# Summing over partitions with ones-matmuls: four tiles of 128 rows and 32 columns, or eight of 64 rows and 32 columns

## The diff under test

The sum of a half uses eight matmuls on tiles of 64 rows and 32 columns: the upper and the lower 64 partitions each have four column tiles and accumulate into their own bank of `rps`. Each tile yields two sums rather than four, so sixteen halves, not eight, share the pair of banks, and the whole pair is copied and stored at the end of a group; the next group begins after both copies. There are nine groups, the last of eight halves. The matrices of ones change to fit, and so does the host's reordering of the sums (left out here). T is as before.

```diff
-PLACES = 8
+PLACES = 16
...
-BANKS = len(HALVES) // PLACES
+GROUPS_OF_SUMS = -(-len(HALVES) // PLACES)
...
-        ones_quad = sb("ones_quad", [128, 60])
-        ones_pair = sb("ones_pair", [128, 60])
+        ones_quad = sb("ones_quad", [128, 62])
+        ones_pair = sb("ones_pair", [128, 62])
...
-            def store(bank):
-                buf = bank % 2
-                act.wait_ge(half_summed, PLACES * (bank + 1))
-                if bank >= 2:
-
-                    act.wait_ge(sums_stored[buf], 16 * (bank // 2))
-                nc.scalar.activation(sums[:, buf, :], rps[:, buf, :], ACT.Copy).then_inc(sums_copied, 1)
-                act.wait_ge(sums_copied, bank + 1)
-                act.dma_start(out[bank], sums[:, buf, :]).then_inc(sums_stored[buf], 16)
+            def store(group):
+
+                act.wait_ge(half_summed, min(PLACES * (group + 1), len(HALVES)))
+                for row in range(2):
+                    if group:
+
+                        act.wait_ge(sums_stored[row], 16 * group)
+                    nc.scalar.activation(sums[:, row, :], rps[:, row, :], ACT.Copy).then_inc(sums_copied, 1)
+                    act.wait_ge(sums_copied, 2 * group + row + 1)
+                    act.dma_start(out[group, row], sums[:, row, :]).then_inc(sums_stored[row], 16)
...
             for q in range(4):
-                nc.gpsimd.memset(ones_quad[32 * q:32 * q + 32, 28 + q:29 + q], 1.0).then_inc(ones_ready, 1)
+                nc.gpsimd.memset(ones_quad[32 * q:32 * q + 32, 30 + q % 2:31 + q % 2], 1.0).then_inc(ones_ready, 1)
             pool.wait_ge(ones_ready, 4)
-            for q in range(2):
-                nc.gpsimd.memset(ones_pair[64 * q:64 * q + 64, 28 + q:29 + q], 1.0).then_inc(ones_ready, 1)
-            pool.wait_ge(ones_ready, 6)
+            nc.gpsimd.memset(ones_pair[:, 30:31], 1.0).then_inc(ones_ready, 1)
+            pool.wait_ge(ones_ready, 5)
...
-                bank, place = m // PLACES, m % PLACES
-                if place == 0 and bank >= 2:
-
-                    pe.wait_ge(sums_copied, bank - 1)
+                group, place = m // PLACES, m % PLACES
+                if place == 0 and group:
+
+                    pe.wait_ge(sums_copied, 2 * group)
...
-                for q in range(4):
-                    last = nc.tensor.matmul(rps[32 * q:32 * q + 32, bank % 2, :],
-                                            ones[:, 28 - 4 * place:60 - 4 * place],
-                                            prod[:, m % PBUF, 0, q // 2, q % 2, :],
-                                            start=place == 0, stop=place == PLACES - 1)
+                end = place == PLACES - 1 or m == len(HALVES) - 1
+                for row in range(2):
+                    for q in range(4):
+                        last = nc.tensor.matmul(rps[32 * q:32 * q + 32, row, :],
+                                                ones[E * row:E * row + E, 30 - 2 * place:62 - 2 * place],
+                                                prod[E * row:E * row + E, m % PBUF, 0, q // 2, q % 2, :],
+                                                start=place == 0, stop=end)
                 last.then_inc(half_summed, 1)
```

More of the change, by code:

```diff
@@ L211, in _ @@
             act.dma_start(mult[:, 0, :, HB:], xm[0, :, :, HB:]).then_inc(mult_loaded[0][1], 16)
[L212 to L215, removed]
+            for group in range(GROUPS_OF_SUMS):
+                store(group)
+            for row in range(2):
+                act.wait_ge(sums_stored[row], 16 * GROUPS_OF_SUMS)
         @block.gpsimd
@@ L292, in sum_half @@
                     ones = ones_pair
-                for q in range(4):
-                    last = nc.tensor.matmul(rps[32 * q:32 * q + 32, bank % 2, :],
-                                            ones[:, 28 - 4 * place:60 - 4 * place],
-                                            prod[:, m % PBUF, 0, q // 2, q % 2, :],
-                                            start=place == 0, stop=place == PLACES - 1)
+                end = place == PLACES - 1 or m == len(HALVES) - 1
+                for row in range(2):
+                    for q in range(4):
[3 more added lines that the diff above has]
+                                                start=place == 0, stop=end)
                 last.then_inc(half_summed, 1)
-            pe.wait_ge(ones_ready, 6)
+            pe.wait_ge(ones_ready, 5)
             for _ in range(WARM):
-                nc.tensor.matmul(rps[0:32, 1, 0:60], ones_quad[:, 0:32], ones_quad[:, :], start=True, stop=True)
+                nc.tensor.matmul(rps[0:32, 1, 0:62], ones_quad[:, 0:32], ones_quad[:, :], start=True, stop=True)
             for m in range(len(HALVES)):
@@ L381 @@
                     p = pair_number(4 * job[1] + row, 4 * job[1] + 2 + q)
-                    order[n, row, q] = p
+                    order[n, row, 2 * q] = p
                     w[n, row, :, E * q:E * q + E] = by_in[p]
@@ L387 @@
                     p = pair_number(2 * k, 2 * k + 1)
-                    order[n, row, s] = p
+                    order[n, row, 2 * s] = p
                     w[n, row, :, E * s:E * s + E] = (by_out if row else by_in)[p]
@@ L395 @@
     args = [nc.dram_tensor(name, a.shape, f32, kind="ExternalInput").ap() for name, a in arrays.items()]
-    args += [nc.dram_tensor("sums_t", (BANKS, 128, CH), f32, kind="ExternalOutput").ap()]
+    args += [nc.dram_tensor("sums_t", (GROUPS_OF_SUMS, 2, 128, CH), f32, kind="ExternalOutput").ap()]
     build(nc, *args)
     got = run_bass_kernel_spmd(nc, [arrays], core_ids=[0]).results[0]
-    sums = np.asarray(got["sums_t"]).reshape(BANKS, 2, 2, PLACES, 4, CH).transpose(0, 3, 1, 2, 4, 5)
+    sums = np.asarray(got["sums_t"]).reshape(GROUPS_OF_SUMS, 2, 2, 2, PLACES, 2, CH).transpose(0, 4, 2, 3, 1, 5, 6)
+    sums = sums.reshape(-1, 2, 2, 4, CH)[:len(HALVES)]
     sums = sums.reshape(NJ, 2, 2, 2, 4, CH).transpose(1, 2, 5, 0, 3, 4).reshape(BATCH, -1)
```

## The program it belongs to

```python
row, col = np.triu_indices(32, k=1)          # 496 pairs of fields
p, q = x[:, row], x[:, col]                  # x: 2048 x 32 x 64, float32
out = jnp.einsum('bni,oni,bno->bn', p, kernel, q)   # kernel: 64 x 496 x 64
```

## Where the time went without the edit

| | |
|---|---|
| median of 3 runs | 616.74 us (616.46 to 617.67) |
| profiled execution, its own time | 616.91 us |
| its span in the trace | 615.1 us |
| TensorE matmuls busy | 595.3 us (97%) |
| TensorE weight loads busy | 197.2 us (32%) |
| VectorE busy | 573.4 us (93%) |
| GpSimd busy | 510.2 us (83%) |
| ScalarE busy | 11.4 us (2%) |
| chain that ended last | VectorE 81%, GpSimd 10%, TensorE 5%, DMA 2% |
| granted TensorE clock | 1.00 |

### Profiler output for the unedited kernel

The page is one execution under the profiler, slowest core; times in us unless marked ns, Lnnn a source line. Parts: engine busy times, 40 slices in busy tenths (PEclk is TensorE's granted clock), DMA queues, the critical chain, the costliest instruction groups (busy, mean ns, idle before and its releaser), DMA issues.

```text
span 615.1 us, 7462 instructions
## 1 busy us (share of the span) xinstructions
PE 595.3 (97%) x3168; PEld 197.2 (32%) x3168; DVE 573.4 (93%) x496; ACT 11.4 (2%) x18; POOL 510.2 (83%) x124
## 2 busy tenths in 40 slices
PE   7999999999999999999999999999999999999997
PEld 4232333333333233333323323332333323333331
DVE  3988999999999989999989989998989989898995
ACT  0000000000000000000000000000000000000000
POOL 0958699999999959999959959995959959595992
PEclk9999999999999999999999999999999999999999
DMA  8996810010500101023050003205004041040000
GB/s 296 403 409 230 302 34 18 10 34 14 163 18 15 37 10 31 9 77 109 9 164 26 30 18 84 92 17 165 13 31 153 27 129 56 21 134 17 1 18 17
DMA packets 23312, 52.90 MB, mean 86 GB/s; under 512 B 2288, under 2 KB 10992, under 8 KB 23280
## 3 DMA queue, kind: packets, MB, share of 16 engines
q1 hardware_dynamic: 19984, 45.88, 22.1%
q10 hardware_dynamic: 3296, 6.56, 3.0%
HBM read 47.97 MB, written 4.46 MB: 85 GB/s over the span
## 4 chain that ended last, share of the span: by engine, by line
DVE 81%; POOL 10%; PE 5%; DMA 2%; issue 1%; POOLq 1%; ACTq 0%; ACT 0%; DVEq 0%
DVE prod L338 81%; POOL prod L235 10%; PE rps L294 3%; PE tps L246 2%; DMA mult<-x_multipliers 2%; POOLq L97 1%; ACTq L210 0%; ACT sums L203 0%; DVEq L337 0%
## 5 line engine op out<-in xcount | busy, mean ns | idle before, releaser
L235 POOL TENSOR_TENSOR prod<-prod 128x2048 f32<-128x2048 f32 x112 | 509.2, 4546 | 92.3 <-DVE prod L338 84.0
L338 DVE TENSOR_TENSOR prod<-tps,mult 128x1024 f32<-128x1024 f32 x464 | 535.7, 1216 | 31.3 <-PE tps L246 26.9
L246 PE MATMUL tps<-xs,weights 64*128 64x512 f32 x1920 | 449.6, 605 | 3.1 <-DMA xs<-x_t 2.1
L246 PEld LDWEIGHTS tps<-xs,weights 64*128 64x128 f32 x1920 | 168.4, 187 | 285.0 <-issue 197.3
L294 PE MATMUL rps<-prod,ones_quad 128*32 128x512 f32 x896 | 119.3, 605 | 11.7 <-POOL prod L235 11.7
L294 PEld LDWEIGHTS rps<-prod,ones_quad 128*32 128x32 f32 x896 | 17.6, 108 | 97.8 <-issue 71.4
L338 DVE TENSOR_TENSOR prod<-tps,xs 128x1024 f32<-128x1024 f32 x32 | 37.7, 1219 | 6.2 <-PE tps L246 6.1
L294 PE MATMUL rps<-prod,ones_pair 128*32 128x512 f32 x192 | 25.2, 604 | 0.0
L203 ACT ACTIVATE sums<-rps 128x512 f32<-128x512 f32 x17 | 10.1, 597 | 597.1 <-PE rps L294 597.1
L254 PE MATMUL tps<-xs,weights 64*64 64x512 f32 x128 | 15.6, 602 | 0.0
L294 PEld LDWEIGHTS rps<-prod,ones_pair 128*32 128x32 f32 x192 | 3.9, 108 | 18.0 <-DVE prod L338 15.2
(11 more groups left out here) (1 smaller groups left out, 0.1 us busy)
## 6 DMA issues: line engine op xcount, KB each, us to landing
mult<-x_multipliers SPq DMA_DIRECT2D x20, 1024.0 KB, 9.0
xs<-x_t SPq DMA_DIRECT2D x31, 512.0 KB, 14.7
weights<-w_t SPq DMA_DIRECT2D x56, 128.0 KB, 2.0
sums_t<-sums ACTq DMA_DIRECT2D x17, 256.0 KB, 2.0
mult<-x_multipliers ACTq DMA_DIRECT2D x4, 256.0 KB, 6.7
mult<-x_multipliers ACTq DMA_DIRECT2D x1, 1024.0 KB, 12.9
weights<-w_t SPq DMA_DIRECT2D x12, 64.0 KB, 2.1
xs<-x_t SPq DMA_DIRECT2D x2, 256.0 KB, 6.4
```

Of the source, the lines that this page charges most:

```text
L235: nc.gpsimd.tensor_tensor(v[:, 0], v[:, 0], v[:, 1], ALU.add).then_inc(added, 1)
L246: last = nc.tensor.matmul(tps[:, buf, row, :], weights[E * row:E * row + E, slot, 128 * h:128 * h + 128], x_part(row, k, b, c), start=True ...
L338: nc.vector.tensor_tensor(prod[:, m % PBUF, h, c], tps[:, i % TBUF], multiplier(job, h, b, c), ALU.mult).then_inc(prod_ready, 1)
```

## Forecast, written ahead of the run

The prediction took VectorE to bound the kernel, with longer sums costing only at twelve breaks and the end: 616.7 + 0.4 + 1.0, about 618.1 us, range 614.0 to 621.0.

## Timing with the edit

Change in run time: +0.46%.

| | before | after |
|---|---|---|
| median of 8 runs | 617.48 us (616.46 to 618.9) | 620.40 us (620.13 to 620.61) |
| ratio, 95% interval | | 1.0046 (1.0037 to 1.0055) |
| profiled execution: time, span | 616.91, 615.1 us | 620.33, 618.3 us |
| TensorE matmuls busy | 595.3 us | 596.6 us |
| VectorE busy | 573.4 us | 573.7 us |

A forecast was written before the change was run, and what follows sets the result against it.

The forecast's parts named there:

- Eight tiles run as four do: In each sum, eight tiles stream all at once like four; the sum's 1.06 us stays or grows by some 0.03 us.
- VectorE alone paces the quads: In the quad halves, VectorE's four back-to-back multiplications, 1,216 ns each, set the pace; sums show only where VectorE waits.
- 0.3 us per half to spare: Before a half's last T chunk, TensorE's loads came 0.54 us after VectorE ended, usually 0.23, so about 0.3 us is spare.
- twelve breaks: Where a pair or diag job breaks the run of quads, the longer sum shows: 12 x 0.03 is 0.4 us.
- The second copy at the end: At the kernel's end, a second copy behind the first: 0.60 us of ScalarE and 0.34 us more, about 1.0 us.
- the store between groups: Between groups, the store needs some 1.6 us, hidden behind a quad half of T.
- The other side: Rival: weights loaded ahead between T and sum save some 0.25 us at twelve places, giving 614.7 us; faster 0.29.

## Review

### Why the time came out above the forecast's middle, on the forecast's side

The kernel became slower by 2.9 us (617.48 to 620.40), because each sum takes 0.023 us longer from its start to the next T (1.019 instead of 0.996 us), and the sum lies in a loop between TensorE and VectorE that sets the pace of nearly all quad halves: 4.654 us each instead of 4.631, and 2.66 us over the stretch that holds them. A second copy at the end adds about 1.1 us. The forecast, 618.1 us with a range of 614.0 to 621.0, had the direction and the parts, but it put the larger cost in the wrong place: it added 1.4 us where 2.9 were measured. That the time fell inside the range is in part luck, for the pace of the quad halves was held to be out of the sums' reach.

- **Eight tiles run as four do, with a sum about 0.03 us longer: right.** It measured 0.023 us, 1.019 from sum to T against 0.996. With four of the eight tiles left it was 0.992 us, with the same tile shape and the same two banks. The forecast's estimate was less sound than its result: eight loads in 0.16 us and one in 0.11 make 0.007 us per further load, 0.06 and not 0.03 for eight more. The trace has the tiles' matmuls start 6.7 ns apart, so the last of eight starts 0.027 us later than the last of four. The Trainium skill, in "TensorE: Matmul & The Clock Gate", section "Part 3: Packing small matmuls — row/col tiling", gives some 4 ns of span per further tile, which for four more makes 0.016 us, an estimate from this figure of the Trainium skill; the trace's 0.023 us is of that order and somewhat more.
- **VectorE alone paces the quads, and TensorE has 0.3 us per half to spare, so that a longer sum costs only at twelve breaks, 0.4 us in all: wrong, and the step that failed.** The 0.54 us that TensorE waited for VectorE before the last T chunk of each half was no spare time. It was part of a loop: last T chunk, sum, first T chunk of the next half, its multiplication, whose end frees the buffer for that half's last T chunk. The four steps, 1.08, 1.00, 1.28 and 1.27 us, make up the period of 4.63 us and hold no slack, and VectorE, back to back by its timeline, waited once per half: its multiplications start 1.141, 1.131 and 1.131 us apart inside a half in both kernels, but the next half's first starts 1.227 us behind the fourth before the change and 1.251 after. With the sums of the kernel before cut from 512 to 480 columns, each lost 0.054 us to the next T, each quad half lost 0.053 us, and the kernel took 611.28 us beside 617.10; with VectorE alone setting the pace that would have stayed hidden, at about 616.7. The same cut in the kernel after gave 614.31 us. Only with the sums of the kernel after cut to 384 columns did VectorE's own pace rule: 4.524 us per quad half, 604.57 us in all.
- **At the breaks, where a pair or diag job interrupts the quads, the sum's growth is paid in full: not seen.** The two idle times of VectorE at a pair job are 0.58 and 1.64 us, before 0.56 and 1.66; their sum is the same.
- **The second copy at the end costs about 1.0 us, and the store between groups is hidden: right.** The second copy starts 1.01 us behind the first, and from the last multiplications' start to the end it is 1.11 us more. With four of the eight tiles, where the quads run at the old pace and the second copy stays, the kernel takes 618.31 us, 1.21 over the kernel before. No sum outside the breaks starts later behind T where a group begins.
- **The other side, T and sums that load weights ahead of each other now that both use 64 rows: did not happen.** (By its own terms, 0.14 and 0.2 us, it would have been worth 0.34 us at a break and not 0.25.) The idle times ahead of the sum's and of T's loads, 0.76 and 0.84 us, are the same before and after; between T's own chunks the loads come after 0.23 to 0.24 us. In the Trainium skill, "TensorEngine Tiling (Array Packing)", section "Key Properties", a change of tiling mode drains the engine; the trace fits that for 64x128 to 64x32, which share the row count and still show these 0.76 and 0.84 us.
- **The start:** the second quad half began 0.57 us earlier after the change, which hides part of the cost. In both it waited for the load of the multipliers, and in the kernel before with the shorter sums it began at 16.10 us, so this may be the scatter of a load as well as the change; which of them is not shown.

### What to carry to other kernels

A short wait on an engine is room only if nothing behind it waits in a circle: follow the buffer that the wait is for, and ask of each step on the way back to it whether it takes longer than where nothing else can hold it. If none does, the loop sets the pace; that its steps add up to the period is no proof, since consecutive times of a steady state always do. The test is to shorten one step and see whether the period falls by as much. A tight ring of buffers (three for four chunks here) can put work of two engines into one such loop, and then the loop, not the busier engine, has the price of every nanosecond. An engine whose operations overlap when their inputs are ready can hide such a wait: compare start-to-start times of a run with inputs ready with those of the steady state, not busy shares.

### What the runs showed of the hardware that was not expected

VectorE, at 1,217 ns per multiplication, starts the next one 1.13 us after the last if its T is ready, so some 80 ns overlap. Where the first of a half waits for TensorE, that overlap is lost, and only 13 ns of idle time show before the change and 35 after, too little for the timeline. Matmuls on different tiles of one sum start 6.7 ns apart, whatever the number of rows. Going from 128-row sums to 64-row sums changed nothing in the cost of switching between T and sum: T's first loads come 0.84 us after the loads ahead of them in both.
